# A long convolution with Toeplitz tiles: the load of each pair of tiles waits for half of the pair before it

**Profile.** One profiled execution on the slowest core, in us unless ns is written; L12 is line 12 of the kernel. 1 busy time (PEld: TensorE's weight loads), 2 busy tenths in 40 slices (PEclk: granted clock), 3 DMA queues, 4 the chain that ended last, 5 costly groups with the idle time before them and its releaser, 6 DMA issues.

```text
span 198.1 us, 6588 instructions; the slowest of 8 cores (192.3 to 198.1 us)
## 1 busy us (share of the span) xinstructions
PE 120.8 (61%) x2896; PEld 98.7 (50%) x2896; DVE 142.8 (72%) x305; ACT 84.4 (43%) x120; POOL 22.7 (11%) x27
## 2 busy tenths in 40 slices
PE   0000010390658452893978489977998579999981
PEld 0000010380547441892867378866988477556730
DVE  3898599799823989536789759789787645766751
ACT  2227038029103375176375227372564324545441
POOL 1377260000010000030101102100000000000000
PEclk9999999999586997599699969999999969999998
DMA  4999373894999999379999976784300000342234
GB/s 90 244 299 303 74 243 113 199 242 123 219 233 245 248 217 238 72 133 244 207 230 239 231 184 171 181 219 128 105 3 7 2 3 0 149 172 109 106 155 166
DMA packets 13886, 32.42 MB, mean 164 GB/s; under 512 B 6242, under 2 KB 6434, under 8 KB 13858
## 3 DMA queue, kind: packets, MB, share of 16 engines
q1 hardware_dynamic: 9874, 25.72, 50.8%
q0 software_dynamic: 1840, 6.03, 10.5%
q10 hardware_dynamic: 2144, 0.25, 1.0%
HBM read 27.50 MB, written 4.49 MB: 161 GB/s over the span
## 4 chain that ended last, share of the span: by engine, by line
DVE 44%; PE 34%; issue 12%; ACT 6%; DMA 1%; another core or an unknown queue 1%; DVEq 0%; ACTq 0%
PE ps L805 13%; PE ps L884 4%; DVE ps L658 4%; DVE y L655 4%; PE ps L939 3%; DVE x L662 3%; DVE xhl L648 2%; PE ps L933 2%; PE ps L947 2%; DVE bt L667 2%; PE ps L896 2%; ACT a_hl L420 2%; DVE work L527 2%; PE ps L905 1%; PE ps L839 1%
## 5 line engine op out<-in xcount | busy, mean ns | idle before, releaser
L805 PE MATMUL ps<-xhl,toep 64*128 64x128 f16 (+11 forms) x2048 | 62.9, 220 | 16.0 <-issue 14.3
L805 PEld LDWEIGHTS ps<-xhl,toep 64*128 64x128 f16 x2048 | 58.1, 100 | 21.8 <-issue 19.5
L776 PE MATMUL ps<-k_v,k_u 128*32 128x32 f32 x128 | 2.6, 243 | 47.0 <-DVE k_v L610 47.0
L776 PEld LDWEIGHTS ps<-k_v,k_u 128*32 128x32 f32 x128 | 2.1, 153 | 47.6 <-issue 25.1
L431 ACT ACTIVATE x<-ps 128x512 f16<-128x512 f32 x16 | 9.6, 598 | 33.2 <-DVE ps L658 33.2
L427 ACT ACTIVATE y<-ps 128x512 f32<-128x512 f32 x16 | 9.4, 589 | 19.9 <-PE ps L805 19.8
L655 DVE TENSOR_TENSOR y<-ps,y 128x512 f32<-128x512 f32 x16 | 11.0, 687 | 8.7 <-ACT y L427 8.4
L819 PE MATMUL ps<-xhl,reverse 128*64 128x256 f16 x128 | 10.9, 291 | 6.3 <-DVE x L662 6.3
L679 DVE SCALAR_TENSOR_TENSOR a_hl<-work,a_hl 64x1024 f16<-64x1024 f32 x8 | 9.8, 1219 | 6.8 <-ACT a_hl L420 6.3
L662 DVE TENSOR_TENSOR x<-ps,x 128x512 f16<-128x512 f32 x16 | 11.0, 686 | 4.7 <-ACT x L431 4.6
L658 DVE COPY_PREDICATED ps<-mask,y 128x512 f32<-128x512 uint8 x16 | 11.2, 700 | 1.6
(11 more groups left out here) (122 smaller groups left out, 219.8 us busy)
## 6 DMA issues: line engine op xcount, KB each, us to landing
toep<-k_rows SPq DMA_DIRECT2D x64, 272.0 KB, 6.5
out<-toep SPq DMA_DIRECT2D x8, 512.0 KB, 2.7
x_back<-in_x_back SPq DMA_DIRECT2D x5, 512.0 KB, 7.6
x_back<-in_x_back POOLq DMA_DIRECT2D x3, 512.0 KB, 9.1
mix<-in_consts SPq DMA_DIRECT2D x1, 512.0 KB
const<-in_consts SPq DMA_DIRECT2D x1, 256.0 KB, 6.3
par_in<-in_par SPq DMA_DIRECT2D x1, 160.0 KB, 2.3
k_rows<-khl ACTq DMA_DIRECT2D x8, 20.0 KB, 9.5
```

The lines of the kernel that those rows point to most:

```text
L805: last = PE.matmul(to, m.toep[rows, q % TS, cols, part], xs, start=(d == 0 and part == 0), stop=(d == LAGS - 1 and part == 0))
```

**Starting point.**

| what | value |
|---|---|
| measured, median of 3 runs | 200.02 us (199.09 to 200.29) |
| the profiled execution: time, span of its slowest core | 199.96 us, 198.1 us |
| TensorE busy, matmuls / weight loads | 120.8 us / 98.7 us |
| VectorE, ScalarE busy | 142.8 us, 84.4 us |
| chain that ended last | VectorE 44%, TensorE 34%, issue 12%, ScalarE 6%, DMA 1% |
| convolution matmuls | first at 38.6 us, last at 155.4 us |
| Toeplitz loads | 64, issued from 32.7 to 138 us |
| one Toeplitz load, issue to landing | least 2.6, median 5.9, most 13.9 us |
| instruction queue (q8) | 23 packets, 0.38 MB |

**Computes.**

```
K = 2.0 * jnp.einsum('hn,hnl->hl', Cs, jnp.exp(P)).real      # 64 channels x 1024 lags
y = jnp.fft.irfft(rfft(u_m, 2L) * rfft(K, 2L))[..., :L] + u_m * D[:, None]
x = x + y * mask
x = x + einsum('bnr,bor->bno', einsum('bni,bri->bnr', x, B1[id1]), A1[id1])   # rank 16
x = x + einsum('bnr,bor->bno', einsum('bni,bri->bnr', x, B2[id2]), A2[id2])   # rank 16
x = x + einsum('bct,bcd->bdt', x, w[id3]) + b[id3]
```

**Patch.** A slot's one semaphore becomes two, one for each side. Before it issues pair q, SyncE now also waits until the side 0 load of pair q - 1 has landed. TensorE waits for both sides' semaphores instead of one.

```diff
-        toep_loaded = [sem(f"toep_loaded{s}") for s in range(TS)]
+        toep_loaded = [[sem(f"toep_loaded{side}_{s}") for s in range(TS)] for side in range(2)]
...
                 def load_toeplitz(q):
 
+                    if q:
+                        sp.wait_ge(toep_loaded[0][(q - 1) % TS], 16 * ((q - 1) // TS + 1))
                     if q >= TS:
                         sp.wait_ge(conv_done, q - TS + 1)
                     for side, h in enumerate(channels(q)):
                         sp.dma_start(m.toep[HALF * side:HALF * (side + 1), q % TS, :, :].rearrange("p t s -> p (t s)"),
                                      bass.AP(m.k_rows.tensor, (h * KPAD + 1) * 2, [[2, HALF], [1, 2 * TW]])
-                                     ).then_inc(toep_loaded[q % TS], 16)
+                                     ).then_inc(toep_loaded[side][q % TS], 16)
...
-                    pe.wait_ge(toep_loaded[q % TS], 32 * (q // TS + 1))
+                    for side in range(2):
+                        pe.wait_ge(toep_loaded[side][q % TS], 16 * (q // TS + 1))
```

**Effect.** Run time went up by 9.5%.

| | before | after |
|---|---|---|
| median of 4 runs | 199.56 us (199.09 to 200.29) | 219.18 us (217.77 to 222.47) |
| ratio, with its 95% interval | | 1.0951 (1.0883 to 1.102) |
| span of the slowest core | 198.1 us | 215.9 us |
| Toeplitz loads: first and last issue | 32.7, 137.7 us | 31.0, 167.5 us |
| last convolution matmul starts | 155.4 us | 173.7 us |

A forecast was written before the change was run, and what follows sets the result against it. The prediction took a VectorE and ScalarE chain, and TensorE's convolutions held up by something other than data, to bound the kernel. 200.0 - 4.5 (shrunken gaps, net) + 0.3 gave about 195.8 us, range 190.5 to 200.6 us.

The forecast's parts named there:

- a pitch of 2.6 us a pair at best, nearer 3.3 us: SyncE's new wait makes a pair's pitch one landing: 2.6 us at best, nearer 3.3 us when others transfer.
- eight pairs, some 20 us, ahead: Toeplitz loads may fall slowly behind the convolutions' 3.1 us a pair, but start eight pairs, some 20 us, ahead.
- TensorE's unexplained gaps: Seven convolution gaps, 14.3 us, read as queued instruction fetches; two thirds of those on the chain go, 5.6 us, 4.5 net.
- TensorE's second wait: Waiting for the second semaphore on TensorE, 32 times a few tens of ns, costs under 1 us, mostly in slack.
- The other side: Landings stay 5.9 us, the lead is eaten up, ten pairs wait 1 us each: about 206 us; slower chance 0.11.

**Why the prediction was wrong.**

The main cause: with the gate SyncE issues the next pair only after a whole landing of the one before, 4.4 us a pair (31 intervals in 136 us), while TensorE used up a pair in 3.1 us. What bound was the wait for the landing and not the DMA engines' rate: between 50 and 80 us their share fell from at least 1.02 to between 0.51 and 0.82, and TensorE's waits for tiles rose from 1.6 to 41.6 us. With the gate one pair further back the same loads went out in time, the waits for tiles were 1.4 us and the kernel took 198.6 us; with the semaphores split and no gate it took 0.996 of before. Measured for the change: 219.18 us against 199.56 us.

**The prediction gave the loads a pitch of 2.6 us a pair at best, nearer 3.3 us.** This step failed, and it turned the sign: the pitch was 4.4 us. The 2.6 us came from a view of everything that touches the tile `toep`, and the final output is stored from memory of that name: its eight stores, median 2.7 us, made up the low end. The line of the Toeplitz loads alone had a least landing of 4.0 us and a median of 6.5 us before the change. At 4.0 us a pair, 32 pairs need 128 us from 32.7 us on, past the 155.4 us at which the last convolution matmul started, so "slower" was to be suspected before any run. (4.0 us was not a floor: after the change the least was 3.5 us, but the mean of the landings that the gate waits for was 4.3 us.)

**It let the loads start eight pairs, some 20 us, ahead.** Wrong. The lead of eight pairs is itself what ungated loads build up while TensorE waits for the kernel products. By 80 us, 32 loads had been issued before the change, of which TensorE had used 16; after it 22 had been issued and nearly 20 used. No lead was left when landings of 5.8 and 6.1 us came, where gathers shared the engines. With the gate on pairs 1 to 11 alone the kernel took 207.43 us (ratio 1.0318), though every later pair was issued without the gate.

**It expected most of TensorE's unexplained gaps, read as instruction fetches, to go, since queues get shorter.** The effect was right, 14.3 to 0.3 us, and larger than the two thirds that I expected; the reason was not. With two pairs allowed instead of eight the queue is far shorter too, and the gaps were 14.4 us. They go, loosely, with how full the DMA engines are: 0.99 to 1.01 with two pairs between 60 and 80 us, 0.51 to 0.63 with one. But the prediction had all seven gaps of before where the engines are near full, and the last one, from 134.96 to 136.25 us, lies in a stretch with a share of 0.66; after the change no gap came between 80 and 90 us, at 0.85. TensorE's own waits for tiles, 41.6 us, may have given the fetches their time as well; no run separates the two. What the runs show is the exchange: 14 us of gaps for 40 us of waits. That the gaps are fetches of instructions fits the trace of before. Of the packets of the instruction queue, 16 KB and about 1.2 us each, one starts inside each of two gaps (at 57.3 us in that from 57.05 to 60.18 us, at 111.8 us in that from 111.13 to 114.52 us), and one starts less than 2.5 us before each of the other five. No run isolated it.

**It priced TensorE's second wait, for the other side's semaphore, at under 1 us.** Right: without the gate the ratio was 0.9961 (0.9889 to 1.0033).

**The other side.** The way that the prediction named to a slower kernel, that SyncE hands out pairs too slowly and TensorE starves, is what happened. It was priced at 206 us with a chance of 0.11 because it was tied to landings of 5.9 us under contention. A median of 4.4 us was enough, and TensorE waited 21 times, not ten, and 41.6 us, not 10.

The Trainium skill, page "DMA: Bandwidth & Descriptors", section "Rules for kernel authors", says to issue a DMA early and wait on it late, so that its fixed cost is overlapped. The runs agree: that cost, an estimated two to three us of 4.4 us by a run whose loads carried 53% of the bytes, was hidden with two pairs in flight and bare with one.

**What to carry to other kernels.**

A gate on a load's landing sets a pitch of one landing per gated group, and 53% of the bytes still took 86% of the landing: compare that with what the consumer uses before you count what shorter queues give. Two groups in flight cost nothing here where one cost 9.5%. Take the landing from the line of those very loads, not from a view of a tile whose memory other transfers also use, and treat the lead of a deep buffer as something that must be built at a rate above the consumer's.

**What was not expected of the hardware.**

- Cutting a load from 272 to 144 KB shortened its median landing only from 4.4 to 3.8 us.
- In an interval with nothing else in the data queues, no byte of a new pair moved in the first 1.4 us after its issue.
- TensorE's gaps in the middle of a pair did not shrink when the pairs in flight were cut from eight to two (14.3 and 14.4 us), and were 0.3 us with one pair in flight, where the DMA share was 0.44 to 0.85 and TensorE waited 41.6 us for tiles.
- After a wait of 5.07 us TensorE ran a pair at a granted clock of 0.50, in 3.09 us instead of 1.76 us; in all the convolution's matmuls took 5.8 us more, with 22.0 us at the lower level where it had been 13.0 us.
